# Copied key rows placed by SBUF-to-SBUF transfers, and two maxima columns turned by one rounded-fp32 matmul

### Which function is being tuned?

```python
def layer0(x):                       # per image: 1024 positions, 32 channels
    h = group_norm(x, 8 groups) * gamma + beta
    q, k, v = h @ wq + bq, h @ wk + bk, h @ wv + bv
    p = softmax((q @ k.T) * 32 ** -0.5)          # 1024 x 1024
    return h + (p @ v) @ wp + bp

def layer1(x):
    q, k, v = x @ Wf + bf, x @ Wg + bg, x @ Wh + bh   # q and k have 4 channels
    return gamma * (softmax(q @ k.T) @ v) + x

out = layer1(layer0(x))
```

### What was edited?

- Rows 32 to 63 of the key stack are filled by one transfer from rows 0 to 31, and rows 64 to 95 by four transfers from the split tile; all are issued by SyncE, the load of `pack_c` behind them. The casts `d` and `l` go.
- The maxima of a job lie in columns 0 and 64 of a 65-column tile that GpSimd clears at the start. One rounded-fp32 matmul with a rounded identity (made by a ScalarE step `i`) turns both, onto partitions 0 and 64; ScalarE then writes the row in two pieces.
- Of the four blocks of `h`, ScalarE makes blocks 2 and 3 (it is an `x` step in its list).
- Within a block, positions are taken in another order, so that each partition stores two neighbouring output rows.
- The lists of all three engines are ordered anew.

```diff
 X_DUP = slice(C, 2 * C)
+SPREAD = P // BLOCK_TILES
+TWO = slice(0, SPREAD + 1, SPREAD)
...
 PE_ORDER = (
-    "Z8@0 E0@0 Z4@0 N0@0 W0@0 Z6@0 G0@0 G1@0 V2@0 V0@0 S0@0 S2@0 S1@0 S3@0 G2@0 G3@0 V1@0 S4@0 M0@0 S5@0 S7@0 S6@0 "
-    "X0@0 X1@0 X2@0 S11@0 S8@0 X3@0 O0@0 O1@0 O2@0 O3@0 S9@0 M1@0 S10@0 S13@0 S15@0 X4@0 S14@0 X5@0 X6@0 T0@0 X7@0 "
...
+    "Z8@0 E0@0 Z4@0 N0@0 Z2@0 W0@0 Z6@0 G0@0 G2@0 G1@0 V2@0 S1@0 S0@0 S2@0 S3@0 V1@0 G3@0 V0@0 S10@0 M0@0 S4@0 S6@0 "
+    "S11@0 X0@0 X1@0 X2@0 S7@0 S5@0 X3@0 O0@0 O1@0 O2@0 O3@0 M1@0 S9@0 S8@0 S15@0 X4@0 X5@0 T0@0 S13@0 X6@0 X7@0 "
...
 ).split()
...
 ACT_ORDER = (
-    "n0@0 d0@0 d2@0 u0@0 k0@0 g0@0 g1@0 d3@0 d1@0 V2@0 V0@0 g2@0 g3@0 V1@0 M0@0 X0@0 X1@0 X2@0 X3@0 o0@0 M1@0 X4@0 "
...
+    "u0@0 n0@0 x2@0 x3@0 k0@0 g0@0 g2@0 g1@0 V2@0 V1@0 i0@0 g3@0 V0@0 M0@0 X0@0 X1@0 X2@0 X3@0 o0@0 M1@0 X4@0 X5@0 "
...
 ).split()
 DVE_ORDER = (
-    "x0@0 x1@0 x3@0 l1@0 l2@0 l3@0 G0@0 x2@0 G1@0 S0@0 S2@0 S1@0 S3@0 F0@0 G2@0 G3@0 S4@0 S5@0 S7@0 S6@0 S11@0 S8@0 "
...
+    "x0@0 x1@0 G0@0 G2@0 G1@0 S1@0 S0@0 S2@0 S3@0 F0@0 G3@0 S10@0 S4@0 S6@0 S11@0 S7@0 S5@0 F1@0 S9@0 S8@0 F2@0 "
...
 ).split()
...
-        mx = [sb(f"mx{i}", [P, len(JOBS[i]), BLOCK_TILES], F32R) for i in range(LAYERS)]
+        mx = [sb(f"mx{i}", [P, len(JOBS[i]), SPREAD + 1], F32R) for i in range(LAYERS)]
...
             sp.dma_start(x_stats[:, :], x_in).then_inc(x_loaded, 16)
+
+            def place_low(b):
+                sp.dma_start(x_st[X_LO, block_cols(b)].bitcast(F32), x_lo[quarter(b), :].bitcast(F32)).then_inc(
+                    lo_placed[b], 16)
+
+            sp.wait_ge(x_split, 1)
+            place_low(0)
+            place_low(1)
+            sp.wait_ge(hi_made, BLOCKS)
+            sp.dma_start(x_st[X_DUP, :].bitcast(F32), x_st[0:C, :].bitcast(F32)).then_inc(dup_placed, 16)
+            place_low(2)
+            place_low(3)
             sp.dma_start(pack_c[:, :], c_in).then_inc(c_loaded, 16)
             for j in ENDS:
                 b = JOBS[1][j][0]
 
                 sp.wait_ge(a_free, in_a(f"T{j}@1") + 1)
-                sp.dma_start(out[block_cols(b), :].rearrange("(t p) c -> p t c", p=P),
+                sp.dma_start(out[block_cols(b), :].rearrange("(p t) c -> p t c", t=BLOCK_TILES),
                              out_sb[:, block_tiles(b), :]).then_inc(out_stored, 16)
             sp.wait_ge(out_stored, 16 * BLOCKS)
...
-                elif kind == "d":
-
-                    nc.scalar.copy(x_st[X_DUP, block_cols(i)], x_stats[quarter(i), 0:STATS]).then_inc(dup_made, 1)
+                elif kind == "x":
+
+                    act.wait_ge(rows_set, 1)
+                    nc.scalar.activation(h[0:C, block_cols(i)], x_stats[quarter(i), 0:STATS], ACT.Identity,
+                                         bias=gn_shift[quarter(i), :], scale=gn_scale[quarter(i), :])._wait_ge(
+                        gn_step, GN_SHIFT).then_inc(h_made["act"], 1)
+                elif kind == "i":
+
+                    nc.scalar.copy(unit[:, :], ident[:, :])._wait_ge(id_loaded, 16).then_inc(unit_made, 1)
...
                 elif kind == "M":
 
-                    row = (g_st, q_st)[l][ONE:ONE + 1, block_cols(JOBS[l][i][0])]
-                    nc.scalar.mul(row, bank_b(s)[0:1, 0:BLOCK], -1.0)._wait_ge(
-                        b_full, in_b(s) + 1).then_inc(b_free, 1)
+                    for t in range(BLOCK_TILES):
+                        at = t * SPREAD
+                        row = (g_st, q_st)[l][ONE:ONE + 1, tile(JOBS[l][i][0] * BLOCK_TILES + t)]
+                        last = nc.scalar.mul(row, bank_b(s)[at:at + 1, 0:P], -1.0)
+                        if t == 0:
+                            last._wait_ge(b_full, in_b(s) + 1)
+                    last.then_inc(b_free, 1)
...
                 wait_once(pool_set, 2)
                 wait_once(hi_made, b + 1)
-                wait_once(dup_made, DUP_ORDER.index(f"d{b}@0") + 1)
-                wait_once(lo_made, LO_ORDER.index(f"l{b}@0") + 1)
+                wait_once(dup_placed, 16)
+                wait_once(lo_placed[b], 16)
...
                 elif kind == "M":
                     bank = bank_b(s)
-                    wait_once(id_loaded, 16)
+                    wait_once(unit_made, 1)
                     wait_once(b_free, free_b(s))
-                    for t in range(BLOCK_TILES):
-                        last = nc.tensor.transpose(bank[:, tile(t)],
-                                                   mx[l][:, i, t:t + 1].bitcast(F32).to_broadcast([P, P]), ident[:, :])
-                        gate(last, max_ready, MAXIMA.index(f"F{i}@{l}") + 1)
-                    last.then_inc(b_full, 1)
+                    gate(nc.tensor.matmul(bank[0:SPREAD + 1, 0:P], mx[l][:, i, :], unit[:, :], start=True, stop=True), max_ready,
+                         MAXIMA.index(f"F{i}@{l}") + 1).then_inc(b_full, 1)
...
-            def low(b):
-                nc.vector.tensor_copy(x_st[X_LO, block_cols(b)], x_lo[quarter(b), :].bitcast(F32)).then_inc(lo_made, 1)
-
...
-            dve.wait_ge(x_split, 1)
-            low(0)
             dve.wait_ge(neg_mean_done, 1)
...
-                                            ALU.add).then_inc(h_made, 1)
-                elif kind == "l":
-
-                    low(i)
+                                            ALU.add).then_inc(h_made["dve"], 1)
...
-                    nc.vector.reduce_max(mx[l][:, i, :], mx_part[l][:, block_tiles(b), 0:keys[-1] + 1], AX)._wait_ge(
+                    nc.vector.reduce_max(mx[l][:, i, TWO], mx_part[l][:, block_tiles(b), 0:keys[-1] + 1], AX)._wait_ge(
...
-            pool.wait_ge(pool_set, 4)
+            for part in mx:
+                nc.gpsimd.memset(part[:, :, :].bitcast(F32), 0.0)._wait_ge(pool_set, 4).then_inc(mx_set, 1)
+            pool.wait_ge(mx_set, LAYERS)
...
-        quarters = x[i].reshape(QUARTERS, STATS, C).transpose(0, 2, 1).reshape(P, STATS)
+        quarters = x[i].reshape(QUARTERS, P, BLOCK_TILES, C).transpose(0, 3, 2, 1).reshape(P, STATS)
```

More of the change, by code:

```diff
@@ L139 @@
 W_ORDER = [s for s in ACT_ORDER if s[0] == "w"]
-DUP_ORDER = [s for s in ACT_ORDER if s[0] == "d"]
-LO_ORDER = ["l0@0"] + [s for s in DVE_ORDER if s[0] == "l"]
-H_BLOCKS = [s for s in DVE_ORDER if s[0] == "x"]
+H_BLOCKS = {e: [s for s in order if s[0] == "x"] for e, order in (("dve", DVE_ORDER), ("act", ACT_ORDER))}
 MAXIMA = [s for s in DVE_ORDER if s[0] == "F"]
@@ L173, in attention_layers @@
         ident = sb("ident", [P, P])
+        unit = sb("unit", [P, P], F32R)
         pack_b = sb("pack_b", [B_ROWS, B_WIDTH])
@@ L213, in attention_layers @@
         id_loaded = sem("id_loaded")
+        unit_made = sem("unit_made")
         b_loaded = sem("b_loaded")
@@ L219, in attention_layers @@
         pool_set = sem("pool_set")
+        mx_set = sem("mx_set")
         fill_set = sem("fill_set")
@@ L232, in attention_layers @@
         w_kept = sem("w_kept")
-        h_made = sem("h_made")
-        hi_made = sem("hi_made")
-        dup_made = sem("dup_made")
+        h_made = {e: sem(f"h_made_{e}") for e in H_BLOCKS}
         x_rounded = sem("x_rounded")
         x_split = sem("x_split")
-        lo_made = sem("lo_made")
+        hi_made = sem("hi_made")
+        dup_placed = sem("dup_placed")
+        lo_placed = [sem(f"lo_placed{b}") for b in range(BLOCKS)]
         key_made = sem("key_made")
@@ L400, in h_ready @@
                 wait_once(rows_set, 2)
-                wait_once(h_made, H_BLOCKS.index(f"x{b}@0") + 1)
+                maker = next(e for e, order in H_BLOCKS.items() if f"x{b}@0" in order)
+                wait_once(h_made[maker], H_BLOCKS[maker].index(f"x{b}@0") + 1)
             def keys_ready(b):
@@ L628, in _ @@
                     b, keys = JOBS[l][i]
+                    dve.wait_ge(mx_set, l + 1)
                     found = max(in_a(f"S{b * BLOCK_SLOTS + k}@{l}") for k in range(keys[-1] + 1)) + 1
-                    nc.vector.reduce_max(mx[l][:, i, :], mx_part[l][:, block_tiles(b), 0:keys[-1] + 1], AX)._wait_ge(
+                    nc.vector.reduce_max(mx[l][:, i, TWO], mx_part[l][:, block_tiles(b), 0:keys[-1] + 1], AX)._wait_ge(
                         a_free, found).then_inc(max_ready, 1)
@@ L634, in _ @@
                     before = job_before(i, 1)
-                    nc.vector.tensor_tensor(fall[:, block_tiles(JOBS[1][i][0])], mx[1][:, before, :].bitcast(F32),
-                                            mx[1][:, i, :].bitcast(F32), ALU.subtract)._wait_ge(
+                    nc.vector.tensor_tensor(fall[:, block_tiles(JOBS[1][i][0])], mx[1][:, before, TWO].bitcast(F32),
+                                            mx[1][:, i, TWO].bitcast(F32), ALU.subtract)._wait_ge(
                         max_ready, max(MAXIMA.index(f"F{j}@1") for j in (before, i)) + 1).then_inc(fall_made, 1)
@@ L734, in _ @@
                 else:
-                    pool.wait_ge(h_made, BLOCKS)
+                    for e, order in H_BLOCKS.items():
+                        if order:
```

(1 more changed line is left out.)

### Where does the old version spend its time?

How to read it: one execution, slowest core, us unless ns; L and a number is a source line. 1 busy time by engine, 2 the same in 40 slices (tenths; PEclk the granted TensorE clock), 3 DMA queues, 4 the chain that set the end, 5 groups by cost and what they waited for, 6 DMA issues and landing times.

```text
span 55.4 us, 1338 instructions; the slowest of 8 cores (54.0 to 55.4 us)
## 1 busy us (share of the span) xinstructions
PE 50.7 (92%) x477; PEld 42.7 (77%) x477; DVE 38.6 (70%) x116; ACT 33.4 (60%) x80; POOL 6.5 (12%) x14
## 2 busy tenths in 40 slices
PE   0899999999999999999997999999999999999900
PEld 0645588977999899879985898978988987888700
DVE  1867799379999689885538799998892970494040
ACT  0599757835759139739759431595585998739100
POOL 3940600894000000000000000000000000000000
PEclk9999999999999999999999999999999999999999
DMA  0370000000000000000000000000000000003101
GB/s 0 99 147 9 0 0 0 0 0 0 0 0 12 0 0 0 0 6 0 6 0 0 12 0 0 0 0 0 12 0 0 0 0 0 0 1 57 25 0 24
DMA packets 1620, 0.57 MB, mean 10 GB/s; under 512 B 1165, under 2 KB 1614, under 8 KB 1614
## 3 DMA queue, kind: packets, MB, share of 16 engines
q1 hardware_dynamic: 1376, 0.34, 2.9%
q10 hardware_dynamic: 238, 0.15, 1.5%
HBM read 0.35 MB, written 0.13 MB: 9 GB/s over the span
## 4 chain that ended last, share of the span: by engine, by line
PE 89%; DVE 3%; ACT 2%; issue 1%; DVEq 0%; ACTq 0%
PE o_ps L537 28%; PE ring_a L488 15%; PE ring_b L511 14%; PE ring_a L441 9%; PE ring_a L460 6%; PE ring_b L469 5%; PE ring_b L498 5%; PE ring_a L561 2%; PE ring_b L453 1%; PE ring_a L550 1%; PE ring_a L554 1%; DVE mx_part L623 1%; ACT probs L378 1%; PE ring_b L449 1%; ACT k_st L350 1%
## 5 line engine op out<-in xcount | busy, mean ns | idle before, releaser
L623 DVE TENSOR_REDUCE mx_part<-ring_a 128x2 f32<-128x512 f32 x32 | 20.5, 685 | 3.5 <-PE ring_a L488 3.3
L378 ACT ACTIVATE probs<-ring_b 128x512 f32<-128x512 f32 x32 | 17.2, 598 | 3.0 <-PE ring_b L511 2.7
L537 PE MATMUL o_ps<-probs,tokens 128*64 128x128 f32 x128 | 8.3, 277 | 0.0
L537 PE MATMUL o_ps<-probs,vh 128*64 128x128 f32 x128 | 8.1, 277 | 0.0
L359 ACT COPY o_sb<-o_ps 128x128 f32<-128x128 f32 x10 | 2.7, 267 | 8.6 <-PE o_ps L537 8.6
L537 PEld LDWEIGHTS o_ps<-probs,tokens 128*64 128x64 f32 x128 | 6.9, 137 | 1.0 <-issue 0.8
L537 PEld LDWEIGHTS o_ps<-probs,vh 128*64 128x64 f32 x128 | 6.9, 137 | 0.7 <-issue 0.2
L488 PE MATMUL ring_a<-k_st,q_st 96*128 96x256 f32 x32 | 6.2, 301 | 0.3 <-ACT k_st L350 0.3
L441 PE MATMUL ring_a<-zeros 128*128 128x256 bf16 x22 | 5.0, 388 | 1.6 <-DVE zeros L568 1.6
L511 PE MATMUL ring_b<-g_st,x_st 128*128 128x256 f32 x32 | 6.1, 299 | 0.0
L511 PE MATMUL ring_b<-q_st,k_st 128*128 128x256 f32 x32 | 6.0, 298 | 0.0
(11 more groups left out here) (73 smaller groups left out, 54.5 us busy)
## 6 DMA issues: line engine op xcount, KB each, us to landing
x_stats<-x_in SPq DMA_DIRECT2D x1, 129.5 KB, 2.1
out<-out_sb SPq DMA_DIRECT2D x4, 32.0 KB, 2.0
pack_b<-pack_b_in ACTq DMA_DIRECT2D x1, 75.7 KB
pack_c<-pack_c_in SPq DMA_DIRECT2D x1, 73.5 KB, 2.5
ident<-ident_in ACTq DMA_DIRECT2D x1, 64.0 KB, 3.3
members<-members_in ACTq DMA_DIRECT2D x1, 2.0 KB
```

The lines of the kernel that those rows point to most:

```text
L378: nc.scalar.activation(probs[j % NP][:, :], bank_b(s)[:, :], ACT.Exp, scale=SCALE[l])._wait_ge(b_full, in_b(s) + 1).then_inc(b_free, 1)
L537: last = nc.tensor.matmul(o_ps[g % NO][q * VW:(q + 1) * VW, 0:BLOCK // 2], values, probs[O_ORDER.index(s) % NP][:, q0:q0 + BLOCK // 2], st ...
L623: nc.vector.reduce_max(mx_part[l][:, block_tiles(b), k:k + 1], bank_a(s)[:, :].rearrange("p (t k) -> p t k", k=BLOCK), AX)._wait_ge(a_full ...
```

### How long did it take before?

| | before |
|---|---|
| time, median of 3 runs | 57.14 us (57.09 to 57.21) |
| the profiled execution, its time | 56.91 us |
| its span on the slowest core | 55.4 us |
| TensorE matmuls busy | 50.7 us (92%), 477 instructions |
| TensorE weight loads busy | 42.7 us (77%) |
| VectorE busy | 38.6 us (70%) |
| ScalarE busy | 33.4 us (60%) |
| GpSimd busy | 6.5 us (12%) |
| granted TensorE clock, mean of each core | 0.993 to 1.0 |
| DMA | 1620 packets, 0.57 MB; 1165 of them under 512 B |
| the chain that ended last | 89% TensorE, 3% VectorE, 2% ScalarE |

### What was expected?

TensorE was taken to bound the kernel, holding 50.7 of the 55.4 us span. Sum: 57.14 - 1.0 (maxima) - 0.3 (start) - 0.1 (stores) + 0.3 (ScalarE) gives 56.0 us, 8 in 10 between 55.2 and 57.0.

### Faster or slower?

Change in run time: -2.6%.

The changed kernel takes 55.66 us (55.63 to 55.68, 4 runs) where the kernel before took 57.16 us beside it: a ratio of 0.9738, 95% interval 0.9722 to 0.9755, 1.5 us faster. The span of its profiled execution is 54.0 us on the slowest core, 55.4 before.

The account below looks back on a forecast made before the run.

Parts of the forecast that it names:

- The 0.3 us at the start: TensorE's start: three G jobs ahead of the scores and two h blocks on ScalarE shorten a 0.70 us wait; 0.3 us saved.
- TensorE saves 1.0 us at the maxima steps: Ten maxima jobs: one rounded-fp32 matmul replaces two fp32 transposes, 0.16 us less each, 1.6 us at most; 1.0 us counted.
- The charge of 0.3 us for ScalarE: Negated-row write in two pieces, perhaps 0.6 us against 0.37; X waits mostly behind other matmuls; 0.3 us lost over all jobs.
- The transfers: Key-stack rows: the copies removed were off the path; transfers land by 9 us, before the first scores at 10.95 us.
- The stores: End of the kernel: storing rows of 256 bytes in place of 128 saves perhaps 0.1 us.

### Why the forecast of the time held and its sum did not

Forecast were 56.0 us, between 55.2 and 57.0; measured 55.66 us against 57.16. The direction and the size hold, in part by luck: of the four terms of the sum two were badly mis-sized, one in each direction, and their errors cancelled in part.

**The main cause is the new order of the steps in the engines' lists, not either of the two mechanisms that the change is named after.** With the new lists alone, and the old maxima step, casts and stores, the kernel took 56.14 us against 57.06 (ratio 0.9836), 0.9 of the 1.5 us. With the new maxima step alone, in the old lists, it took 57.17 us against 57.09. With the SBUF-to-SBUF transfers replaced by casts in the changed kernel it took 55.70 us, no different from 55.66. Two of the four h blocks moved to ScalarE with the lists and were not tried apart.

**The step that missed most: the new order was credited with 0.3 us, at the start, and with nothing behind it.** It gave 0.9 us, and over half of that in one place. At 28.6 to 29.9 us TensorE's chain before went over two casts and an exponential on ScalarE, with 0.31 us of plain idle time on TensorE. The first score step of the second layer takes the PSUM bank that one cast (K0, which writes a block of keys of the second layer) must empty, and ScalarE had K0 behind another cast and an exponential. Moving K0 alone ahead in the old list brought the kernel from 57.06 to 56.60 us, about half of what all lists bring. It stood in the profile: behind the first maxima step the chain before is TensorE's up to 52.7 us, with this one ScalarE detour in it. A smaller piece is the fourth maxima step, which took 0.41 us in the chain before and 0.25 in the new order, where three X steps more stand ahead of it.

**The 0.3 us at the start came, but not as reasoned.** The 0.70 us wait for a bank at 11.48 us did leave the chain, and from the first query matmul to the first maxima step it is 6.61 us, 7.21 before. But the new TensorE list also puts two more filler matmuls ahead, and the first query matmul starts 0.47 us later (7.71 against 7.24 us), though the block of h that it reads was done by about 6.9 us. So the first maxima step came only 0.13 us earlier, at 14.32 us. What the kernel does without the two fillers was not tried. With the new lists alone the first group of value matmuls starts at 16.89 us, 17.18 before: 0.15 us of that by the first maxima step, and 0.14 behind it.

**"TensorE saves 1.0 us at the maxima steps" held for TensorE, but only as a pair with a loss.** With the one matmul taken in fp32 rather than rounded fp32, all else as in the changed kernel, it took 56.67 us, and a step was again 0.22 us: the rounding is worth 1.0 us. The maxima piece in the chain fell from 0.22 to 0.06 us where nothing held it, but scores or turned keys behind it took 0.05 us more, so most steps give back about 0.1 us in place. The ratio of 3.7 of the two pieces agrees with the Trainium skill, page "FP8 and Floating Point Precision", section "TensorE Precision Notes", which counts four passes for true fp32.

**The charge of 0.3 us for ScalarE was too small: it was 0.7 us.** The joined matmul leaves its two rows on partitions 0 and 64, and ScalarE must write them in two pieces, 0.54 us a step instead of 0.37. The forecast had X wait for this mostly behind other matmuls. At equal TensorE time per step, the two-piece write made the kernel 0.70 us slower (56.67 against 55.97 us), and the chains show where: four stretches are longer by 0.16 to 0.18 us each, so about four of the ten steps have the longer write bare. So in the new lists the step is worth about 1.0 us on TensorE less 0.7 us on ScalarE, 0.3 us in all (55.97 to 55.66). In the old lists it is worth nothing: two maxima steps stood side by side in ScalarE's list, their writes grew from 0.64 to 1.11 us in a row, and the chain ran over ScalarE from 41.95 to 46.83 us. The new list puts an X step between them.

**The transfers** were judged rightly: the copies were off the path, and the last transfer of key rows, issued at about 7.4 us, landed by about 9.3 us, near the 9 us forecast and ahead of the first scores at 10.81 us. **The stores** of 256-byte rows were not tried alone, but the 0.1 us forecast fits all eight profiles: from the start of the last VectorE step to the end of the span it is 2.20 to 2.25 us in the four kernels that have them (2.21 in the changed one, 54.0 - 51.79) and 2.34 to 2.39 us in the four that do not (2.39 before, 55.4 - 53.01). It lies inside the 0.17 us between the new lists alone (56.14) and the changed kernel with its old maxima step (55.97), which the intervals don't tell apart.

### What carries over to other kernels?

In a kernel of fixed step lists over a bank ring, look in the chain for the few pieces that are not the bounding engine's, find which step must empty the bank, and move that step first: one moved cast was worth about 0.5 us here, and a matmul made nearly four times cheaper, with the longer write that it brought, 0.3. Before a cheaper step on the bounding engine is credited, ask what its reader now does; if the result lies on other partitions and its reader needs two instructions, price those where the next step waits, and measure the step within the lists it will live in.

### What did the runs show that was not expected?

A rounded-fp32 matmul of only 128 columns is still 0.06 us in the chain, in proportion to the 0.12 us of one with 256 columns, but the piece behind it can be 0.05 us longer than elsewhere; why was not tried. ScalarE's write of one row of 128 elements took 266 ns and of 256 elements 372 ns, so a piece half as long costs over two thirds.

The first fp32 matmuls of 256 columns (queries, two records each) took 0.43 us a record in the chain after (2.56 us for six, at 7.71 us) and 0.22 us from 12.95 us on (0.43 us for two), with the granted clock shown as 1.00 in both stretches. The kernel before shows the slower rate too (1.83 us for four at 7.24 us). When the rate changes differs between the cores of one execution: on core 1 of the changed kernel the same six records took 1.53 us from 7.11 us on, the first maxima step stood at 12.56 us, and the span was 52.3 us, 1.7 us under that of the slowest core. TensorE had been at work since 1.6 us with gaps on both; what sets the change of rate was not tried.
